# Gated cross-attention with a LoRA feed-forward: context second among the loads, keys before queries, and all five queues reordered

### What does this kernel compute?

```python
# per batch row; H = 16 heads of DH = 64, SCALE = DH ** -0.5
q = layernorm(x) @ Wq
k, v = split(context @ Wkv)
sim = where(mask, q @ k.T * SCALE, -max)
attn = softmax(clip(sim, -5.0, 5.0))
x = x + tanh(g_xattn) * ((attn @ v) @ Wo + bo)

h = layernorm(x)
top1 = argmax(h @ gate_W.T + gate_b)             # one of 8 experts
inter = relu(h @ wi_W.T + wi_b + lora of expert top1)
x = x + tanh(g_ffn) * (inter @ wo_W.T + wo_b)
```

### What was edited?

`WARM_UP` goes from 11 to 7, and the six products of `fill` move ahead of the turned x. The context becomes the second load; Wk's first piece is third and Wq's first is fourth. TensorE makes the first piece of the keys directly behind the turned x, then two pieces of the queries. ScalarE and VectorE treat the context first and Wk before Wq. The splits of Wk 0.1 and 0.3, Wq 0.2, Wv, Wo 0.0 and the gate move from VectorE to GpSimd, and those of Wf and Wi 0.1 to VectorE; other sums, and the rests of the attention output, change hands too. Everything computed stays the same.

```diff
@@ -3,41 +3,41 @@
 from contextlib import ExitStack
 
 TENSOR_ORDER = (
-    "xT 0.0, fill 0.6, q 0.0, k 0.0, k 0.1, q 0.1, scores 0.0, scores 0.1, v 0.0, k 0.2, q 0.2, scores 0.2, "
-    "scores 0.3, v 0.1, v 0.2, v 0.3, xT 1.0, apply 0.0, scores 0.4, scores 0.5, q 0.3, k 0.3, apply 0.1, "
-    "v 1.0, q 1.0, k 1.0, scores 0.6, scores 0.7, apply 0.2, k 1.1, q 1.1, scores 1.0, scores 1.1, apply 0.3, "
-    "v 1.1, scores 1.2, scores 1.3, q 1.2, k 1.2, apply 1.0, scores 1.4, scores 1.5, wo 0.0, wo 0.1, q 1.3, "
-    "k 1.3, apply 1.1, x2T 0.0, scores 1.6, v 1.2, v 1.3, gate 0.0, scores 1.7, apply 1.2, downT 0.0, up 0.0, "
-    "up 0.1, apply 1.3, add_lora 0.0, add_lora 0.1, wo 1.0, up 0.2, wo 1.1, add_lora 0.2, wo_end 1.0, "
-    "wo_end 1.1, up 0.3, add_lora 0.3, y 0.0, x2T 1.0, y 0.1, gate 1.0, up 1.0, up 1.1, downT 1.0, up 1.2, "
+    "fill 0.6, xT 0.0, k 0.0, q 0.0, q 0.1, scores 0.0, k 0.1, scores 0.1, q 0.2, k 0.2, scores 0.2, "
+    "scores 0.3, v 0.0, v 0.1, k 0.3, q 0.3, scores 0.4, scores 0.5, xT 1.0, apply 0.0, v 0.2, v 0.3, q 1.0, "
+    "k 1.0, scores 0.6, scores 0.7, apply 0.1, v 1.0, k 1.1, q 1.1, scores 1.0, scores 1.1, apply 0.2, v 1.1, "
+    "q 1.2, apply 0.3, v 1.2, k 1.2, scores 1.2, scores 1.3, apply 1.0, wo 0.0, wo 0.1, k 1.3, q 1.3, "
+    "scores 1.4, scores 1.5, apply 1.1, x2T 0.0, scores 1.6, v 1.3, gate 0.0, scores 1.7, apply 1.2, downT 0.0, "
+    "up 0.0, up 0.1, wo 1.0, add_lora 0.0, add_lora 0.1, apply 1.3, up 0.2, add_lora 0.2, wo 1.1, wo_end 1.0, "
+    "up 0.3, wo_end 1.1, add_lora 0.3, y 0.0, x2T 1.0, y 0.1, gate 1.0, up 1.0, up 1.1, downT 1.0, up 1.2, "
     "add_lora 1.0, add_lora 1.1, add_lora 1.2, up 1.3, add_lora 1.3, y 1.0, y_end 1.0, y 1.1, y_end 1.1")
 SCALAR_ORDER = (
-    "hi:wq 0.0, hi:wk 0.0, xT 0.0, ctx 0.0, hi:wk 0.1, q 0.0, k 0.0, hi:wq 0.1, k 0.1, hi:wv 0.0, hi:wk 0.2, "
-    "q 0.1, hi:gate 0.0, hi:wq 0.2, hi:wv 0.1, v 0.0, exp 0.0, k 0.2, exp 0.1, q 0.2, v 0.1, hi:wk 0.3, "
-    "hi:wq 0.3, v 0.2, exp 0.2, xT 1.0, v 0.3, exp 0.3, ctx 1.0, hi:wo 0.0, q 0.3, tanh 0.0, k 0.3, hi:wi 0.0, "
-    "hi:wf 0.1, o 0.0, exp 0.4, v 1.0, exp 0.5, k 1.0, q 1.0, hi:wo 0.1, hi:wi 0.1, exp 0.6, exp 0.7, k 1.1, "
-    "o 0.1, q 1.1, exp 1.0, o 0.2, exp 1.1, o 0.3, v 1.1, hi:wf 0.0, q 1.2, k 1.2, exp 1.2, exp 1.3, q 1.3, "
-    "exp 1.4, k 1.3, o 1.0, x2T 0.0, exp 1.5, v 1.2, exp 1.6, v 1.3, downT 0.0, o 1.1, exp 1.7, hi:lora 0.0, "
-    "o 1.2, up 0.0, up 0.1, o 1.3, up 0.2, up 0.3, x2T 1.0, downT 1.0, up 1.0, up 1.1, up 1.2, up 1.3")
+    "ctx 0.0, hi:wk 0.0, xT 0.0, hi:wq 0.0, k 0.0, hi:wq 0.1, hi:wk 0.2, q 0.0, hi:wk 0.1, q 0.1, hi:wq 0.2, "
+    "k 0.1, exp 0.0, hi:wv 0.0, q 0.2, exp 0.1, hi:wk 0.3, hi:wq 0.3, k 0.2, exp 0.2, v 0.0, hi:gate 0.0, "
+    "v 0.1, exp 0.3, k 0.3, hi:wv 0.1, q 0.3, tanh 0.0, xT 1.0, hi:wf 0.1, ctx 1.0, v 0.2, hi:wo 0.0, v 0.3, "
+    "exp 0.4, exp 0.5, hi:wo 0.1, o 0.0, k 1.0, q 1.0, v 1.0, exp 0.6, exp 0.7, k 1.1, o 0.1, q 1.1, v 1.1, "
+    "q 1.2, exp 1.0, hi:wi 0.1, o 0.2, v 1.2, exp 1.1, exp 1.2, k 1.2, o 0.3, exp 1.3, k 1.3, hi:wi 0.0, q 1.3, "
+    "hi:wf 0.0, o 1.0, exp 1.4, exp 1.5, x2T 0.0, o 1.1, v 1.3, exp 1.6, hi:lora 0.0, downT 0.0, o 1.2, "
+    "exp 1.7, up 0.0, o 1.3, up 0.1, up 0.2, up 0.3, x2T 1.0, downT 1.0, up 1.0, up 1.1, up 1.2, up 1.3")
 VECTOR_ORDER = (
-    "x_stats 0.0, x_stats 0.1, x_norm 0.0, lo:wk 0.0, bounds 0.0, xT 0.0, lo:wq 0.0, ctx 0.0, q 0.0, lo:wk 0.1, "
-    "k 0.0, lo:wq 0.1, k 0.1, lo:wv 0.0, q 0.1, clip 0.0, lo:wq 0.2, clip 0.1, k 0.2, x_stats 1.0, x_stats 1.1, "
-    "q 0.2, lo:wv 0.1, clip 0.2, x_norm 1.0, lo:wk 0.3, clip 0.3, norm 0.0, xT 1.0, sum 0.3, ctx 1.0, q 0.3, "
-    "k 0.3, clip 0.4, clip 0.5, norm 0.1, sum 0.5, lo:wo 0.0, q 1.0, biases 0.0, clip 0.6, k 1.0, clip 0.7, "
-    "norm 0.2, sum 0.7, clip 1.0, k 1.1, clip 1.1, q 1.1, norm 0.3, clip 1.2, lo:gate 0.0, clip 1.3, q 1.2, "
-    "sum 1.1, k 1.2, clip 1.4, x2 0.0, norm 1.0, x2 0.1, x2_stats 0.0, x2_stats 0.1, q 1.3, x2_norm 0.0, "
-    "sum 1.4, clip 1.5, k 1.3, x2T 0.0, clip 1.6, norm 1.1, choose 0.0, clip 1.7, norm 1.2, sum 1.7, o 1.1, "
-    "lo:lora 0.0, up 0.0, norm 1.3, o 1.3, up 0.1, x2 1.0, x2_stats 1.0, up 0.2, x2 1.1, x2_stats 1.1, up 0.3, "
-    "x2_norm 1.0, y 0.0, x2T 1.0, y 0.1, choose 1.0, up 1.0, up 1.1, up 1.2, up 1.3, y 1.0, y 1.1")
+    "x_stats 0.0, x_stats 0.1, x_norm 0.0, ctx 0.0, lo:wk 0.0, xT 0.0, lo:wq 0.0, k 0.0, bounds 0.0, lo:wq 0.1, "
+    "q 0.0, clip 0.0, q 0.1, k 0.1, clip 0.1, q 0.2, clip 0.2, k 0.2, x_stats 1.0, x_stats 1.1, clip 0.3, "
+    "x_norm 1.0, k 0.3, sum 0.0, sum 0.1, q 0.3, clip 0.4, xT 1.0, clip 0.5, sum 0.2, ctx 1.0, norm 0.0, "
+    "biases 0.0, sum 0.3, q 1.0, k 1.0, clip 0.6, clip 0.7, norm 0.1, k 1.1, q 1.1, clip 1.0, norm 0.2, q 1.2, "
+    "lo:wf 0.1, clip 1.1, norm 0.3, clip 1.2, clip 1.3, o 0.2, sum 1.2, k 1.2, norm 1.0, x2 0.0, lo:wi 0.1, "
+    "x2_stats 0.0, x2 0.1, x2_stats 0.1, sum 1.3, k 1.3, x2_norm 0.0, clip 1.4, clip 1.5, q 1.3, norm 1.1, "
+    "x2T 0.0, clip 1.6, choose 0.0, norm 1.2, clip 1.7, o 1.2, lo:lora 0.0, up 0.0, lo:wf 0.0, norm 1.3, o 1.3, "
+    "up 0.1, up 0.2, x2 1.0, x2_stats 1.0, x2 1.1, x2_stats 1.1, up 0.3, x2_norm 1.0, y 0.0, x2T 1.0, y 0.1, "
+    "choose 1.0, up 1.0, up 1.1, up 1.2, up 1.3, y 1.0, y 1.1")
 GPSIMD_ORDER = (
-    "ones 0.0, x_rstd 0.0, lo:wk 0.2, x_rstd 1.0, sum 0.0, sum 0.1, sum 0.2, lo:wq 0.3, o 0.0, sum 0.4, "
-    "sum 0.6, o 0.1, o 0.2, lo:wi 0.0, o 0.3, sum 1.0, lo:wo 0.1, residual 0.0, sum 1.2, residual 1.0, sum 1.3, "
-    "lo:wf 0.0, x2_rstd 0.0, o 1.0, x2_bias 0.0, sum 1.5, lo:wf 0.1, sum 1.6, lo:wi 0.1, o 1.2, x2_rstd 1.0, "
-    "x2_bias 1.0")
+    "ones 0.0, x_rstd 0.0, lo:wk 0.1, lo:wq 0.2, lo:wk 0.2, lo:wv 0.0, lo:wk 0.3, lo:wq 0.3, x_rstd 1.0, "
+    "lo:wv 0.1, sum 0.4, lo:wo 0.1, sum 0.5, lo:gate 0.0, sum 0.6, residual 0.0, o 0.0, o 0.1, sum 0.7, "
+    "lo:wo 0.0, sum 1.0, sum 1.1, o 0.3, x2_rstd 0.0, lo:wi 0.0, o 1.0, residual 1.0, sum 1.4, sum 1.5, "
+    "x2_bias 0.0, sum 1.6, o 1.1, sum 1.7, x2_rstd 1.0, x2_bias 1.0")
 SYNC_ORDER = (
-    "x 0.0, w:wk 0.0, w:wq 0.0, ctx 0.0, w:wk 0.1, w:wq 0.1, row 0.0, w:gate 0.0, w:wv 0.0, w:wq 0.2, w:wk 0.2, "
-    "w:wv 0.1, x 1.0, w:wo 0.1, w:wq 0.3, w:wk 0.3, ctx 1.0, w:wf 0.1, w:wo 0.0, w:wi 0.0, w:wf 0.0, w:wi 0.1, "
-    "w:lora 0.0, store 0.0, store 0.1, store 1.0, store 1.1")
+    "x 0.0, ctx 0.0, w:wk 0.0, w:wq 0.0, w:wq 0.1, w:wk 0.2, w:wk 0.1, w:wq 0.2, w:gate 0.0, w:wv 0.0, x 1.0, "
+    "w:wk 0.3, ctx 1.0, w:wq 0.3, w:wo 0.0, w:wf 0.0, row 0.0, w:wo 0.1, w:wv 0.1, w:wf 0.1, w:wi 0.0, "
+    "w:wi 0.1, w:lora 0.0, store 0.0, store 0.1, store 1.0, store 1.1")
 WHOLE_STEPS = []
 
 
@@ -79,7 +79,7 @@
     LIMIT = 5.0 / SCALE
     EPS = 1e-5
     HALF = INNER // 2
-    WARM_UP = 11
+    WARM_UP = 7
 
     TENSOR, SCALAR, VECTOR, GPSIMD, SYNC = [
         in_order(text) for text in (TENSOR_ORDER, SCALAR_ORDER, VECTOR_ORDER, GPSIMD_ORDER, SYNC_ORDER)]
```

### Where does the old version spend its time?

The page is one execution under the profiler, slowest core; times in us unless marked ns, Lnnn a source line. Parts: engine busy times, 40 slices in busy tenths (PEclk is TensorE's granted clock), DMA queues, the critical chain, the costliest instruction groups (busy, mean ns, idle before and its releaser), DMA issues.

```text
span 121.9 us, 2782 instructions; the slowest of 8 cores (120.4 to 121.9 us)
## 1 busy us (share of the span) xinstructions
PE 115.6 (95%) x1126; PEld 100.0 (82%) x1126; DVE 84.1 (69%) x154; ACT 55.5 (45%) x84; POOL 47.3 (39%) x56
## 2 busy tenths in 40 slices
PE   5988999999999999999969999999999999999991
PEld 5967989886886978759739995886879998999990
DVE  0337889996779989999964769779937485262611
ACT  4045598569559596576630034652832111005300
POOL 5200041396202504459999835799150024000000
PEclk9999999999999999999999999999999999999999
DMA  3789999994000000000000000031000000110011
GB/s 86 169 303 246 357 332 228 312 319 175 0 0 5 3 0 0 8 0 0 0 8 0 0 0 5 0 90 66 0 0 0 5 0 2 41 43 5 0 43 43
DMA packets 3884, 8.82 MB, mean 72 GB/s; under 512 B 560, under 2 KB 1072, under 8 KB 3872
## 3 DMA queue, kind: packets, MB, share of 16 engines
q1 hardware_dynamic: 3872, 8.65, 23.6%
HBM read 8.13 MB, written 0.52 MB: 71 GB/s over the span
## 4 chain that ended last, share of the span: by engine, by line
PE 83%; DVE 7%; DMA 5%; ACT 1%; issue 1%; SPq 1%
PE o_ps L571 11%; PE s_ps L555 10%; PE g_ps L651 6%; PE g_ps L510 6%; PE g_ps L502 6%; PE g_ps L515 6%; DMA wq_in<-in_Wq 5%; PE g_ps L525 4%; PE s_ps L627 3%; PE g_ps L655 3%; PE g_ps L627 3%; PE g_ps L528 3%; PE g_ps L532 3%; PE den_ps L577 3%; DVE exp_sum L757 2%; PE g_ps L589 2%
## 5 line engine op out<-in xcount | busy, mean ns | idle before, releaser
L752 DVE SCALAR_TENSOR_TENSOR s_ps<-s_ps,bound 128x1024 f32<-128x1024 f32 x16 | 19.5, 1224 | 1.6 <-PE s_ps L555 1.6
L442 ACT ACTIVATE exp_s<-s_ps 128x1024 f32<-128x1024 f32 x16 | 16.3, 1023 | 2.8 <-DVE s_ps L752 2.8
L384 POOL TENSOR_TENSOR exp_sum<-exp_s 128x512 f32<-128x512 f32 x10 | 13.3, 1333 | 7.8 <-ACT exp_s L442 7.8
L571 PE MATMUL o_ps<-exp_s,v 128*32 128x256 f32 x256 | 15.5, 382 | 0.0
L388 POOL TENSOR_TENSOR oT_lo<-o_raw,oT_hi 128x512 fp32r<-128x512 f32 x6 | 8.7, 1448 | 15.4 <-ACT oT_hi L408 15.4
L571 PEld LDWEIGHTS o_ps<-exp_s,v 128*32 128x32 f32 x256 | 7.5, 109 | 5.2 <-issue 0.2
L408 ACT ACTIVATE qT_hi<-g_ps 128x512 fp32r<-128x512 f32 x8 | 4.8, 596 | 13.8 <-PE g_ps L515 13.8
L357 POOL TENSOR_SCALAR var_eps<-moments 128x2 f32<-128x2 f32 x4 | 0.9, 215 | 19.4 <-DVE moments L671 19.4
L555 PE MATMUL s_ps<-qT_hi,kT_hi 64*128 64x256 f32 x64 | 7.3, 308 | 0.0
L663 DVE TENSOR_TENSOR qT_lo<-g_ps,qT_hi 128x512 fp32r<-128x512 f32 x8 | 5.5, 682 | 2.2 <-ACT qT_hi L408 2.2
L408 ACT ACTIVATE kT_hi<-g_ps 128x512 fp32r<-128x512 f32 x8 | 4.8, 597 | 4.3 <-PE g_ps L515 4.3
(11 more groups left out here) (135 smaller groups left out, 305.6 us busy)
## 6 DMA issues: line engine op xcount, KB each, us to landing
wk_in<-in_Wk SPq DMA_DIRECT2D x4, 256.0 KB, 7.9
wq_in<-in_Wq SPq DMA_DIRECT2D x4, 256.0 KB, 8.2
wv_in<-in_Wv SPq DMA_DIRECT2D x2, 512.0 KB, 9.6
wo_in<-in_Wo SPq DMA_DIRECT2D x2, 512.0 KB, 13.2
wf_in<-in_wf SPq DMA_DIRECT2D x2, 512.0 KB, 15.7
wi_in<-in_wi SPq DMA_DIRECT2D x2, 512.0 KB, 16.9
c_in<-in_ctxT SPq DMA_DIRECT2D x2, 257.0 KB, 9.7
x_s<-in_x SPq DMA_DIRECT2D x2, 256.0 KB, 6.7
```

The source lines that it names most:

```text
L384: pool.tensor_tensor(*sum_of(k), ALU.add).then_inc(gpsimd_sum, 1)
L442: act.activation(exp_s[:, k % 4, :, :, :], s_ps[k % 2][:, :, :, :], ACT.Exp, scale=SCALE) \
L571: pe.matmul(o_ps[rows, half, :], v[:, j, 4 * k + n, 32 * half:32 * half + 32], exp_s[:, slot, h, j, :], start=half + j == 0, stop=j == JC - 1,
L752: dve.scalar_tensor_tensor(s, s, -LIMIT, limit.to_broadcast([128, 2 * JC, T]), ALU.max, ALU.min).then_inc(clipped, 1)
```

### What were the times without the change?

| what | value |
|---|---|
| time, median of 3 runs | 123.7 us (123.68 to 124.54) |
| profiled execution: time, span of its slowest core | 123.85 us, 121.9 us |
| spans of the eight cores | 120.4 to 121.9 us |
| TensorE busy | 115.6 us (95%) |
| VectorE busy | 84.1 us (69%) |
| ScalarE busy | 55.5 us (45%) |
| GpSimd busy | 47.3 us (39%) |
| granted TensorE clock | 1.0 on nearly every core |

### What did the forecast say?

TensorE was taken to bound the kernel, 115.6 us busy of a 121.9 us span. Gains of 0.9 us at the head and 0.5 us later took 123.7 to 122.3 us; new pauses made it 122.4, range 121.4 to 124.0.

### What happened to the run time?

The edit saved 0.98% of the run time.

| | before | after |
|---|---|---|
| time, median of 20 runs | 123.91 us | 122.62 us |
| ratio after to before, 95% interval | | 0.9902 (0.9879 to 0.9925) |
| profiled execution: time, span of its slowest core | 123.85 us, 121.9 us | 123.93 us, 121.8 us |
| median span of its eight cores | 121.05 us | 120.05 us |

A forecast was written before the change was run, and what follows sets the result against it.

The forecast's parts named there:

- the forecast's row: At the head: first query product starts at 9.44 us, as Wq's first piece lands third, at 7.76 us, and is rounded early.
- the two extra identity products: At the head: thirteen instead of eleven stand ahead of the turned x, costing up to 0.9 us, none reaching the path.
- The denominators' wait of 1.02 us: Later, in one apply step: moving VectorE's 2.41 us sum to GpSimd and splits off VectorE was counted as 0.5 us gained.
- The forecast's reserve: On the later wait: only 0.5 us of 1.02 us counted as gained, since the same crowding may show up elsewhere.
- The 0.9 us of the head: At the head: key products start near 8.4 us, counted as 8.7 after 0.3 us for pauses, against about 9.6 before.
- The strongest way to slower: GpSimd's three key and query splits in a row pause TensorE 1 to 3 us, ending at 125.0 us; slower: 0.11.

### Why was the prediction right in its time, and what it had wrong?

**The main cause: TensorE's stream of real products starts earlier.** The time was forecast at 122.4 us and measured at 122.62 us. On the median core of the profiled executions the first projection product started at 8.70 us before and at 7.73 us after, 0.97 us earlier, and from there to the last product both kernels take the same (109.69 and 109.67 us). With only the first loads, the first steps and the identity products of the change, the kernel before was 0.96 us faster (ratio 0.9923); with these put back to the old order, the changed kernel was 0.8% slower than before. The forecast put this term at 0.9 us, and the size held. The forecast gave 0.52 to faster by over 1% and 0.37 to within 1%; with 0.98% (0.75 to 1.21%) neither is excluded.

**Where the early start comes from: right in size, by another mechanism on most cores.** The forecast said that the third load held up the queries, since ScalarE rounded it ahead of the turned x, and that with the context second and Wk third the rounding of Wk would release the keys near 8.4 us. That was read from the slowest core, where the third load landed at 7.76 us and TensorE waited 0.45 us ahead of the queries. On the other seven cores of the kernel before no wait stood there: TensorE went from the turned x through six identity products (1.50 us) to the queries, and the rounded turned x that these need was ready only 0.05 to 0.46 us earlier. After the change the identity products stand ahead of the turned x, and the keys, which need nothing of x, follow it directly. The turned x starts 0.33 us later (7.16 us against 6.83), and the first projection follows it by 0.51 us in place of 1.80. Wk's rounding released the keys on three cores of eight. On the slowest core, where that rounding began at 8.70 us, they started at 9.47 us; the slowest core before had started at 9.44 us, so there nothing was gained. So the forecast's row was not the one that set the time on most cores, and that 0.9 us came out was in part luck.

Both halves of the new head are needed: with the new load order but the query step first the kernel took 1.0088 of the time before, and with the key step first but the old load order the keys started at 9.49 us, and on four of the six cores compared the clock also fell to half for about 3 us. What moving the identity products is worth alone wasn't measured.

**"Nothing of the two extra identity products reaches the path."** Not as said. On core 0 TensorE went straight from the identity products to the turned x at 7.22 us, while its input was ready at 6.76 us, and the keys had to follow. But with two products fewer the kernel was no faster (ratio 0.9918 against 0.9902), as other chains end at nearly the same time. No cost in time was measured, though not for the reason given.

**"The denominators' wait of 1.02 us goes, and I count 0.5 us of it."** The wait did go, and in the profiled executions the later stretch became no shorter (109.69 to 109.67 us): there this term brought nothing. VectorE had added a sum in 2.41 us while GpSimd split a piece of Wo; after the change GpSimd makes that sum in 1.30 us and nothing waits, but VectorE normalises x for the feed-forward part beside GpSimd's split of Wi, one instruction of it taking 2.50 us in place of 0.41, and the scores wait 0.56 and 0.16 us near 75 us. A wait of 0.29 us for x's second normalised tile near 100 us is also new. The collision was moved, not removed. Moving the split of Wi by one place took it away: the ratio fell to 0.9791, and the stretch to 108.4 us. The forecast's reserve, "the same crowding may show up elsewhere", named this. How much of the 0.5 us was real stays open: behind the old head the new later orders made the median core 0.35 us slower (121.8 us against 121.45), behind the new head 0.5 us faster (120.05 us against 120.55), the last two measured at different times.

**The sum.** The 0.9 us of the head, plus the 0.5 us, was given as 1.4 us; measured were 1.2 us (0.93 to 1.50). The median core gained 1.0 us in the two profiled executions, but 1.4 us from the middle of 36 executions of the kernel before (121.45 us) to the middle of 17 of the changed one (120.05 us). So it isn't settled whether the head's 0.97 us is all, or the later orders add up to 0.4 us.

**The strongest way to slower,** three splits by GpSimd at 1.81 us each holding up TensorE, did not happen: each took 1.3 us, and no product waited for one. The 1.81 us of the kernel before was itself a collision, with VectorE's split of Wv:

```profile
16.41 1.23 DVE L663 TENSOR_TENSOR wv_lo<-wv_in,wv_hi 128x1024 fp32r<-128x1024 f32 x1 [0.26 <-ACT wv_hi L408]
16.98 1.81 POOL L369 TENSOR_TENSOR wk_lo<-wk_in,wk_hi 128x512 fp32r<-128x512 f32 x1 [10.80 <-ACT wk_hi L408]
```

**Why the collisions cost so much.** The sum before, with two SBUF inputs, and the normalising after, from SBUF to SBUF, each ran beside a split of 2.4 us by GpSimd and took about as long as GpSimd did: 2.41 us for the sum, 2.50 us for the normalising. The split beside the sum, in the kernel before:

```profile
59.30 2.41 POOL L369 TENSOR_TENSOR wo_lo<-wo_in,wo_hi 128x1024 fp32r<-128x1024 f32 x1
```

In the kernel with Wi's split later, VectorE read PSUM beside that same 2.39 us split (the query's rest, 0.68 us, and the output's scaling, 0.69 us) and was not slowed. The Trainium skill, "SBUF — State Buffer", section "Who interferes with whom", says that VectorE with two SBUF inputs, or in a two-port mode, shares a port pair with GpSimd that one of them holds for a whole instruction, and that VectorE with at most one SBUF input outside those modes doesn't contend. The rows of the sum and of the PSUM steps agree; that the normalising ran in a two-port mode is shown by no row. Working from SBUF to SBUF isn't enough by itself: beside the later split VectorE's reciprocal (0.20 us) and transpose (0.45 us) did so and were no slower than elsewhere.

### What carries over to other kernels?

When an engine is busy 95% of the span, time is won at its first useful instruction and in its pauses: list both for all cores, since the slowest core of one profile can be the one that caught a late load. Change the order of loads and the order of the steps that use them together; each without the other made this kernel slower. Let fillers stand ahead of the first real step, not between it and the next. Before counting a removed wait as gain, look for where its cause (here a long SBUF step of GpSimd beside VectorE) lands in the new order, and move that step to stand beside VectorE's PSUM work.

### What did the runs show of the hardware that was not expected?

- **The granted clock fell after a short pause.** With the old load order under the new steps, TensorE paused 1.09 us on one core, the granted clock was 0.50 from 10 to 13 us (the lower level, 1.2 GHz), and a group of four products took 1.05 us in place of 0.63; it cost 1.2 us. Another core paused 2.50 us and kept the full clock.
- **The first identity products run at half pace although the profile gives a granted clock of 1.0.** Fourteen passes took 3.35 or 3.36 us (0.24 us each) after the change on every core; the next twelve took 2.72 us on core 0 and 1.79 us on core 7. The twelve behind the turned x took 1.50 us (0.125 us each) before the change. From 5 to 6 us core 7 ran ten passes and core 0 seven, with 1.00 granted on both, so the pace doubles at a different time on each core.
- **GpSimd is slowed too.** Its split of a 128x512 piece took 1.3 us after the change, and 1.81 us beside VectorE's split of Wv in the kernel before.
